# Half norms of the distance matrix carried by ScalarE's bias instead of TensorE transposes

## The chip, the cores and the metric

The kernel runs on one core of one Trainium2 chip. The metric is the device time of one execution in microseconds (us); lower is better. Three runs of the kernel before took 2030.22, 2030.36 and 2030.42 us.

## The reference, cut to what matters

32 independent batches of x (256 nodes x 512 features) go through four residual layers, each followed by a layer norm: an attention layer, a kernel layer, a convolution with adj squared, and a second kernel layer with other weights. The change touches only the two kernel layers, numbered l = 0 and 1 in the code:

```python
z_l = jnp.einsum('bnd,ed->bne', h, W_lang)
z_g = jnp.einsum('bnd,ed->bne', h, W_grav)
v = jnp.einsum('bnd,ed->bne', h, W_V)
...
zn = z_l / jnp.maximum(jnp.linalg.norm(z_l, axis=-1, keepdims=True), EPS)
A_l = jnp.maximum(jnp.einsum('bnd,bmd->bnm', zn, zn), 0.0) * not_eye
sq = jnp.sum(z_g * z_g, axis=-1, keepdims=True)
d2 = jnp.maximum(sq + jnp.swapaxes(sq, -1, -2) - 2.0 * jnp.einsum('bnd,bmd->bnm', z_g, z_g), 0.0)
A_g = jnp.exp(-d2 / (2.0 * sigma * sigma)) * not_eye
...
K = w_l * K_l + (1.0 - w_l) * K_g
out = jnp.einsum('bnm,bmd->bnd', K, v)
```

So a Gaussian of squared distances is needed: the Gram matrix of z_g, less half the squared norm of its row and less half the squared norm of its column. The half norm of the row n is constant along a row; the half norm of the column m has to be laid along the columns.

## The kernel before, in words

All matrix products are in fp32 split into a high and a low part. A batch is two tiles of 128 nodes. Two batches (the sets s = 0 and 1, each with four PSUM banks of its own, `psum0` and `psum1`) are in flight, half a period apart, so that one set's vector work lies under the other's products. The order on each engine is written out by hand in the functions `middle_slot`, `seam_slot` and `last_slot`, one copy per engine; engines wait for one another through semaphores alone, and each runs its list strictly in the written order. For every pair of batches there are two middle slots (some 26.7 us each) and two seam slots (some 33.9 us each), 15 times over, with a start of one more seam slot and an end of two middle slots and the last one. That makes 32 middle slots, 31 seam slots that prepare another batch, and one last slot. In each slot TensorE computes z and the Gram matrices of one set (s), while the other set (r) finishes its kernel layer, goes through layer 2 or the attention layer, and has its normalised x transposed at the slot's end for the next slot.

The kernel layer's steps that the change touches, in the order of the data:

- `gram` (L505) leaves half of the symmetric product in a PSUM bank: kind 0 (language) in bank 3, kind 1 (gravity) in bank 1. `copy_gram` has ScalarE copy the bank to SBUF, and `symmetrise` (L517) adds the transpose of that copy onto the bank with four 128 x 128 transposes that accumulate.
- `gauss_start` (DVE, L1273) takes the diagonals of the copy of kind 1 by two products with the identity, then writes `gbias` (the row's bias for the exponential) and the negative half norms `rnq[1]`, and `spread` (L1245) lays the half norms out as a 128 x 256 matrix.
- `norm_rows` (TensorE), which stands at the beginning of the next slot, makes two transposes (L349) that lay the inverse norms of kind 0 along the columns, and four transposes (L552) that add the half norms of kind 1 onto bank 1. Its end (`dist_done`) releases `gauss`, ScalarE's exponential.
- `values_head` (L531, L532; eight products) and `values_tail` (L538; four products) make v for one tile of nodes; `split_v` rounds it on ScalarE and corrects it on DVE.
- `normalise` finishes a layer norm: tile 0 on DVE (L1118), tile 1 on ScalarE, both behind `norm_shift` (DVE, L1113), which waits for POOL's inverse standard deviation. `transpose_x` (eight transposes, L349) needs both tiles; `split_xt` rounds the transposed x on ScalarE, and the next slot's first product, `project_hi` (L479), waits for the first of those two roundings through `hth_ready`.

ScalarE's operations all have line L724 in the profile, because one helper records them; they are told apart by their tiles. DVE's corrections likewise all have L1024.

Of the kernel before, what the change touches and what calls it, by code (L numbers as in the profile page):

```python
# [42 lines left out]
def gnn_stack(nc, x, adj, wq, wk, bm, w1l, w1g, w1v, w1o, gate1, sigma1, bias2,  # L43
# [9 lines left out]
    with ctx:  # L53
# [144 lines left out]
        vl_ready = sems("vl_ready")  # L198
        mat_ready = sems("mat_ready")
        bc_done = sems("bc_done")  # L200
        dist_done = sems("dist_done")
        masked_ready = sems("masked_ready")
        cos_ready = sems("cos_ready")
        gauss_ready = sems("gauss_ready")
# [126 lines left out]
        def _(pe):  # L331
# [178 lines left out]

            def symmetrise(s, j, l, kind):

                pe.wait_ge(gram_copied[s], j * 4 + (2 * l + kind + 1))
                bank, half = halves(psum[s][:, (3, 1)[kind], :]), halves(M[s][:, (1, 3)[kind], :])
                for n in range(NT):
                    for m in range(NT):
                        last = mm(bank[:, n, m * P:(m + 1) * P], half[:, m, n * P:(n + 1) * P], ident[:],  # L517
                                  is_transpose=True, start=False, stop=(n == NT - 1 and m == NT - 1),
                                  skip_group_check=True)
                last.then_inc(sym_done[s], 1)  # L520
# [19 lines left out]

            def norm_rows(s, j, l, values_in_bank=True):

                pe.wait_ge(mat_ready[s], j * 4 + (2 * l + 1))
                if values_in_bank:
                    pe.wait_ge(vl_ready[s], j * 4 + (2 * l + 1))
                for t in range(NT):
                    last = flip(psum[s][:, 0, t * P:(t + 1) * P], squares(M[s][:, 2, :])[:, t, :])
                last.then_inc(bc_done[s], 1)
                pe.wait_ge(mat_ready[s], j * 4 + (2 * l + 2))
                for n in range(NT):  # L550
                    for t in range(NT):
                        last = mm(halves(psum[s][:, 1, :])[:, n, t * P:(t + 1) * P],  # L552
                                  squares(M[s][:, 2, :])[:, NT + t, :], ident[:], is_transpose=True,
                                  start=False, stop=(n == NT - 1 and t == NT - 1), skip_group_check=True)
                last.then_inc(dist_done[s], 1)

            def transpose_k(s, j, l, lo_next=None):

# [61 lines left out]
            def middle_slot(s, js, l, r, jr):  # L620

                norm_rows(r, jr, 0)
                project_hi(s, js, l, 0, (0, 1, 2, 3))
                project_lo(s, js, l, 0, (0, 1))
                project_lo(s, js, l, 0, (2, 3))
                project_hi(s, js, l, 1, (0, 1))
                transpose_k(r, jr, 0)
                project_lo(s, js, l, 1, (0, 1))
                mix_values(r, jr, 0)
                project_hi(s, js, l, 1, (2, 3))  # L630
                project_lo(s, js, l, 1, (2, 3))
                gram(s, js, l, 0)
                gram(s, js, l, 1)
                symmetrise(s, js, l, 0)
                layer2(r, jr)
                symmetrise(s, js, l, 1)
                values_head(s, l, 0)
                values_tail(s, l, 0)
                values_head(s, l, 1)
                transpose_x(r, jr, 1)  # L640
                values_tail(s, l, 1)

            def seam_slot(s, js, l, r, jr, jn):
# [29 lines left out]
                    sum_rows(r, jn)  # L673
                symmetrise(s, js, l, 0)
                values_head(s, l, 0)
                symmetrise(s, js, l, 1)
                values_tail(s, l, 0)
                values_head(s, l, 1)
                values_tail(s, l, 1)
                if jn is not None:  # L680
                    transpose_x(r, jn, 0)

            def last_slot(s, j, r):

# [37 lines left out]
        def _(act):  # L722
# [114 lines left out]

            def copy_gram(s, j, l, kind):
                act.wait_ge(gram_done[s], j * 4 + (2 * l + kind + 1))
                run(M[s][:, (1, 3)[kind], :], psum[s][:, (3, 1)[kind], :]).then_inc(gram_copied[s], 1)  # L840

            def split_v(s, j, l, n, turn=None, home=None):
                act.wait_ge(v_done[s], j * 4 + (2 * l + (n if turn is None else turn) + 1))
# [1 line left out]

            def gauss(s, j, l):

                act.wait_ge(dist_done[s], j * 2 + (l + 1))
                for n in range(NT):
                    run(halves(M[s][:, 1, :])[:, n, :], halves(psum[s][:, 1, :])[:, n, :], ACT.Exp,  # L850
                        scale=inv_s2[l][:], bias=gbias[s][:, n:n + 1]).then_inc(gauss_ready[s], 1)
# [84 lines left out]
            def seam_slot(s, js, l, r, jr, jn):  # L936
# [22 lines left out]
                    shift_x(r, jn)  # L959
                if jn is not None:  # L960
                    sum_row(r, jn)
                copy_gram(s, js, l, 1)
                if jn is None:
                    last_normalise(r, jr)
                split_v(s, js, l, 0)
                if jn is not None:
                    normalise(r, jn, 0)
                split_v(s, js, l, 1)
                if jn is not None:
                    split_xt(r, jn, 0)  # L970
# [33 lines left out]
        def _(dve):  # L1004
# [236 lines left out]
                low(VL[s][:, n, :], psum[s if home is None else home][:, 2 * n, :],  # L1241
                    VH[s][:, n, :]).then_inc(vl_ready[s], 1)

            def spread(s, kind):
                nc.vector.tensor_copy(  # L1245
                    squares(M[s][:, 2, :])[:, NT * kind:NT * (kind + 1), :],
                    rnq[s][:, kind, :].unsqueeze(2).to_broadcast([P, NT, P])).then_inc(mat_ready[s], 1)

            def squares_l(s, j, l):

                dve.wait_ge(gram_copied[s], j * 4 + (2 * l + 1))
                for n in range(NT):
                    ins = nc.vector.tensor_tensor_reduce(
                        squares(M[s][:, 2, :])[:, n, :], M[s][:, 1, n * (nodes + P):n * (nodes + P) + P], ident[:],
                        2.0, 0.0, ALU.mult, ALU.add, diag[s][:, 0, n:n + 1])
                own(s, j, ins)
                ts(sq_l[s][:], diag[s][:, 0, :], EPS_KERNEL ** 2, None, ALU.max).then_inc(sq_ready[s], 1)  # L1257

            def spread_l(s, j, l):
                dve.wait_ge(rn_ready[s], j * 2 + (l + 1))  # L1260
                spread(s, 0)

            def cosine_start(s, j, l):

# [3 lines left out]

            def gauss_start(s, j, l):

                dve.wait_ge(gram_copied[s], j * 4 + (2 * l + 2))
                for n in range(NT):
                    ins = nc.vector.tensor_tensor_reduce(  # L1273
                        squares(M[s][:, 2, :])[:, 2 + n, :], M[s][:, 3, n * (nodes + P):n * (nodes + P) + P], ident[:],
                        2.0, 0.0, ALU.mult, ALU.add, diag[s][:, 1, n:n + 1])
                own(s, j, ins)
                ts(gbias[s][:], diag[s][:, 1, :], -0.5, inv_s2[l][:], ALU.mult, ALU.mult)
                own(s, j, ts(rnq[s][:, 1, :], diag[s][:, 1, :], -0.5, None, ALU.mult))
                spread(s, 1)

            def kernel_rows(s, j, l):

# [82 lines left out]
            def middle_slot(s, js, l, r, jr):  # L1365
# [16 lines left out]
                split_z(s, js, l, 1, 1)  # L1382
                squares_l(s, js, l)
                split_x2(r, jr)
                spread_l(s, js, l)
                gauss_start(s, js, l)
                norm_stats(r, jr, 2)
                norm_var(r, jr, 2)
                split_v(s, js, l, 0)
# [5 lines left out]
            def seam_slot(s, js, l, r, jr, jn):  # L1395
# [42 lines left out]
                    norm_stats(r, jn, 0)  # L1438
                    norm_var(r, jn, 0)
                spread_l(s, js, l)  # L1440
                split_v(s, js, l, 0)
                if jn is not None:
                    norm_shift(r, jn, 0)
                    normalise(r, jn, 0)
                gauss_start(s, js, l)
                cosine_start(s, js, l)
                if jn is not None:
                    split_xt(r, jn, 0)
# [1 line left out]
            def last_slot(s, j, r):  # L1450
# [10 lines left out]
                split_z(s, j, 1, 1, 1)  # L1461
                last_norm_shift(r, j)
                squares_l(s, j, 1)
                spread_l(s, j, 1)
                gauss_start(s, j, 1)
                cosine_start(s, j, 1)
                kernel_rows(s, j, 1)
                kernel_mix(s, j, 1)
# [106 lines left out]
```

## Time and profile before

| what | value |
|---|---|
| median of three runs | 2030.36 us |
| the profiled execution, whole | 2030.99 us |
| its span, first to last instruction | 2029.2 us |
| TensorE busy (products, PE) | 2000.1 us, 99% of the span |
| TensorE busy (weight loads, PEld) | 1809.8 us, 89% |
| VectorE busy (DVE) | 1664.5 us, 82% |
| ScalarE busy (ACT) | 1054.2 us, 52% |
| granted TensorE clock | 0.998 of full speed |

The profiled execution took 0.63 us more than the median of the runs, and 1.8 us of it lie outside the span. Products are pipelined in the trace, so a product's own duration is longer than the step from its start to the start of the next; a step is read from a group's start to the next group's start, or from the chain.

### The profile page before, as it was taken

The page shows a single profiled execution, that of the slowest core. Times are in us where ns is not written, and L with a number is a line of the kernel's source. Part 1 is how long each engine was busy: PE and PEld are TensorE (multiplying, and loading weights), DVE is VectorE, ACT ScalarE, POOL GpSimd, SP SyncE. Part 2 cuts the span into 40 slices and gives each one's busy share as a digit, 9 for nine tenths or more (in the row PEclk, how much of TensorE's full clock was granted, in tenths as well). Part 3 has the DMA queues.
Part 4 walks back from the last instruction along what each step waited for, and adds up shares of the span by engine and source line. Part 5 has one row for each costly group of instructions (what it writes and reads, how often), then busy time and mean ns, then how long its engine had stood idle before and what let it go on. Part 6 is the DMA issues. An engine that isn't in the chain of part 4 may idle for free.

```text
span 2029.2 us, 34335 instructions
## 1 busy us (share of the span) xinstructions
PE 2000.1 (99%) x13308; PEld 1809.8 (89%) x13308; DVE 1664.5 (82%) x4431; ACT 1054.2 (52%) x1964; POOL 149.4 (7%) x199
## 2 busy tenths in 40 slices
PE   7999999999999999999999999999999999999998
PEld 6889999989989989999989988988999998998987
DVE  5677878888788888878888787888878888887886
ACT  5545546455554645546455554645545454554643
POOL 0000010100001000010100001000010100001010
PEclk9999999999999999999999999999999999999999
DMA  4100010000001000010000001000000000001000
GB/s 146 52 11 12 1 42 1 12 32 12 32 1 42 1 11 32 1 42 1 31 13 11 32 1 42 1 11 32 12 32 1 32 11 11 32 1 43 1 11 32
DMA packets 23667, 44.67 MB, mean 22 GB/s; under 512 B 2640, under 2 KB 2896, under 8 KB 23504
## 3 DMA queue, kind: packets, MB, share of 16 engines
q1 hardware_dynamic: 23504, 42.48, 6.2%
q8 instruction: 105, 1.72, 0.4%
q14 instruction: 58, 0.48, 0.1%
HBM read 25.70 MB, written 16.78 MB: 21 GB/s over the span
## 4 chain that ended last, share of the span: by engine, by line
PE 94%; DVE 4%; ACT 1%; issue 1%; DMA 0%; SPq 0%; POOLq 0%; POOL 0%; DVEq 0%; ACTq 0%
PE psum L505 12%; PE psum L490 12%; PE psum L341 11%; PE psum L349 8%; PE psum L479 8%; PE psum L480 8%; PE psum L431 6%; PE psum L538 5%; PE psum L345 5%; PE psum L532 4%; PE psum L531 4%; PE psum L435 3%; PE psum L517 3%; PE psum L587 1%; PE psum L594 1%; PE psum L588 1%
## 5 line engine op out<-in xcount | busy, mean ns | idle before, releaser
L1024 DVE TENSOR_TENSOR zs<-psum,zs 128x512 fp32r<-128x512 f32 (+1 forms) x456 | 265.6, 609 | 84.8 <-ACT zs L724 81.4
L724 ACT ACTIVATE zs<-psum 128x512 fp32r<-128x512 f32 (+1 forms) x456 | 233.3, 535 | 163.5 <-PE psum L490 107.0
L505 PE MATMUL psum<-xs,zs 128*128 128x256 f32 x2048 | 268.3, 284 | 0.0
L505 PEld LDWEIGHTS psum<-xs,zs 128*128 128x128 f32 x2048 | 256.1, 191 | 2.4
L724 ACT ACTIVATE vs<-psum 128x512 fp32r<-128x512 f32 x128 | 75.9, 593 | 270.1 <-PE psum L538 268.0
L349 PE MATMUL psum<-ident,full 128*128 128x128 f32 x1348 | 188.5, 276 | 10.2 <-DMA full<-in_L_gnn_wk_dram 5.0
L349 PEld LDWEIGHTS psum<-ident,full 128*128 128x128 f32 x1348 | 150.7, 141 | 47.4 <-DVE full L1118 31.7
L724 ACT ACTIVATE full<-psum 128x512 f32<-128x512 f32 x160 | 91.7, 593 | 157.6 <-PE psum L349 109.4
L431 PE MATMUL psum<-vs,zs 128*128 128x512 f32 x512 | 141.5, 398 | 1.6 <-ACT vs L724 1.6
L341 PE MATMUL psum<-vs,zs 128*128 128x512 f32 x512 | 139.0, 393 | 1.1 <-DVE vs L1024 1.1
L1100 DVE BATCH_NORM_STATS2 stats<-full 128x6 f32<-128x512 f32 x192 | 129.8, 690 | 4.4
L1516 POOL TENSOR_TENSOR rnq<-sq_l,minus_half 128x2 f32<-128x2 f32 x64 | 60.0, 937 | 889.1 <-DVE sq_l L1257 889.1
L1024 DVE TENSOR_TENSOR vs<-psum,vs 128x512 fp32r<-128x512 f32 x128 | 87.7, 685 | 35.0 <-ACT vs L724 35.0
L1502 POOL TENSOR_TENSOR rstd<-veps,minus_half 128x2 f32<-128x2 f32 x96 | 66.2, 689 | 598.0 <-DVE veps L1108 598.0
L431 PEld LDWEIGHTS psum<-vs,zs 128*128 128x128 f32 x512 | 91.7, 188 | 19.5 <-ACT vs L724 2.0
L1024 DVE TENSOR_TENSOR xs<-psum,xs 128x512 fp32r<-128x512 f32 x128 | 82.4, 685 | 32.0 <-ACT xs L724 32.0
L341 PEld LDWEIGHTS psum<-vs,zs 128*128 128x128 f32 x512 | 91.3, 188 | 17.7 <-ACT zs L724 1.3
L724 ACT ACTIVATE vs<-full 128x512 fp32r<-128x512 f32 x128 | 80.0, 633 | 47.8 <-DVE full L1186 46.9
L531 PE MATMUL psum<-w1vo_hi,xs 128*128 128x512 f32 x256 | 103.0, 402 | 0.0
L531 PE MATMUL psum<-w0vo_hi,xs 128*128 128x512 f32 x256 | 103.0, 402 | 0.0
L724 ACT ACTIVATE full<-full,mix 128x256 f32<-128x256 f32 x128 | 58.2, 502 | 83.8 <-DVE full L1298 83.8
L532 PE MATMUL psum<-w1vo_lo,xs 128*128 128x512 f32 x256 | 100.4, 392 | 0.0
(210 smaller groups left out, 5135.4 us busy)
## 6 DMA issues: line engine op xcount, KB each, us to landing
full<-in_x_dram SPq DMA_DIRECT2D x32, 512.0 KB, 4.1
out_dram<-full SPq DMA_DIRECT2D x31, 512.0 KB, 3.0
full<-in_L_gnn_W_lang_dram SPq DMA_DIRECT2D x2, 1024.0 KB, 5.3
full<-in_L_gnn_W_grav_dram SPq DMA_DIRECT2D x2, 1024.0 KB, 6.8
full<-in_L_gnn_W_O_dram SPq DMA_DIRECT2D x2, 1024.0 KB, 5.6
full<-in_L_gnn_W_V_dram SPq DMA_DIRECT2D x2, 1024.0 KB, 5.1
out_dram<-full SPq DMA_DIRECT2D x2, 256.0 KB, 2.0
full<-in_adj_dram SPq DMA_DIRECT2D x1, 256.0 KB, 2.6
```

Of the source, the lines that this page charges most:

```text
L341: mm(dst, a, b, start=(n == 0), stop=False)
L349: return mm(dst, src, ident[:], is_transpose=True, start=True, stop=True)
L431: mm(psum[s][:, bank, :], y[s][:, t, o * P:(o + 1) * P], ATH[s][t], start=(t == 0 and y is YTH), stop=False)
L479: mm(project_bank(s, kind, e), top, HTH[s][:, d, :], start=(d == 0 and e % 2 == 0), stop=False)
L480: mm(project_bank(s, kind, e), wl[:, d, cols], HTH[s][:, d, :], start=False, stop=False)
L490: last = mm(project_bank(s, kind, e), wh[:, d, cols], HTL[s][:, d, :], start=False, stop=(e % 2 == 1 and d == FT - 1))
L505: last = mm(halves(bank)[:, n, :], y[:, e, n * P:(n + 1) * P], HTH[s][:, e, :], start=(y is ZH[s][kind] and e == 0 and n == 0), stop=(y is ...
L531: mm(bank, xh, wh, start=(i == 0), stop=False)
L532: mm(bank, xh, wl, start=False, stop=False)
L724: return nc.scalar.activation(dst, src, func, **kw)
L1024: return tt(dst, src, plain(hi), ALU.subtract)
L1100: own_later(s, nc.vector.bn_stats(stats[s][:, n, :], src))
```

## The change

Ahead of its rows: the negative half norms no longer go through TensorE. They enter as a per-partition bias in ScalarE's copy of the Gram bank of kind 1, so that the transpose of the copy (which `symmetrise` makes anyway) carries them to the columns. The copy is therefore made in two halves, one for each tile of nodes, each with its own bias column, and it waits for the half norms, which DVE now takes from the PSUM bank itself. The four transposes L552, the second spreading on DVE and the semaphore `dist_done` go; `gauss` waits for the second symmetrising. The second symmetrising moves later in TensorE's lists, `copy_gram` of kind 1 moves later in ScalarE's seam slot, and `gauss_start` earlier in DVE's lists.

```diff
@@ symmetrise (TensorE)
-                pe.wait_ge(gram_copied[s], j * 4 + (2 * l + kind + 1))
+                pe.wait_ge(gram_copied[s], j * 6 + (3 * l + 2 * kind + 1))
@@ norm_rows (TensorE)
                 last.then_inc(bc_done[s], 1)
-                pe.wait_ge(mat_ready[s], j * 4 + (2 * l + 2))
-                for n in range(NT):
-                    for t in range(NT):
-                        last = mm(halves(psum[s][:, 1, :])[:, n, t * P:(t + 1) * P],
-                                  squares(M[s][:, 2, :])[:, NT + t, :], ident[:], is_transpose=True,
-                                  start=False, stop=(n == NT - 1 and t == NT - 1), skip_group_check=True)
-                last.then_inc(dist_done[s], 1)
@@ middle_slot (TensorE)
                 layer2(r, jr)
+                values_head(s, l, 0)
                 symmetrise(s, js, l, 1)
-                values_head(s, l, 0)
                 values_tail(s, l, 0)
@@ seam_slot (TensorE)
                 values_head(s, l, 0)
-                symmetrise(s, js, l, 1)
                 values_tail(s, l, 0)
                 values_head(s, l, 1)
                 values_tail(s, l, 1)
                 if jn is not None:
                     transpose_x(r, jn, 0)
+                symmetrise(s, js, l, 1)
@@ copy_gram (ScalarE)
-                run(M[s][:, (1, 3)[kind], :], psum[s][:, (3, 1)[kind], :]).then_inc(gram_copied[s], 1)
+                if kind == 0:
+                    run(M[s][:, 1, :], psum[s][:, 3, :]).then_inc(gram_copied[s], 1)
+                    return
+                act.wait_ge(half_ready[s], j * 2 + (l + 1))
+                for n in range(NT):
+                    run(halves(M[s][:, 3, :])[:, n, :], halves(psum[s][:, 1, :])[:, n, :], ACT.Identity,
+                        bias=rnq[s][:, 1, n:n + 1]).then_inc(gram_copied[s], 1)
@@ gauss (ScalarE)
-                act.wait_ge(dist_done[s], j * 2 + (l + 1))
+                act.wait_ge(sym_done[s], j * 4 + (2 * l + 2))
@@ seam_slot (ScalarE)
-                copy_gram(s, js, l, 1)
                 if jn is None:
                     last_normalise(r, jr)
                 split_v(s, js, l, 0)
                 if jn is not None:
                     normalise(r, jn, 0)
+                copy_gram(s, js, l, 1)
                 split_v(s, js, l, 1)
@@ gauss_start (DVE)
-                dve.wait_ge(gram_copied[s], j * 4 + (2 * l + 2))
+                dve.wait_ge(gram_done[s], j * 4 + (2 * l + 2))
...
-                own(s, j, ts(rnq[s][:, 1, :], diag[s][:, 1, :], -0.5, None, ALU.mult))
-                spread(s, 1)
+                ts(rnq[s][:, 1, :], diag[s][:, 1, :], -0.5, None, ALU.mult).then_inc(half_ready[s], 1)
@@ middle_slot and last_slot (DVE)
+                gauss_start(s, js, l)
                 spread_l(s, js, l)
-                gauss_start(s, js, l)
@@ seam_slot (DVE)
                 spread_l(s, js, l)
-                split_v(s, js, l, 0)
+                gauss_start(s, js, l)
                 if jn is not None:
                     norm_shift(r, jn, 0)
                     normalise(r, jn, 0)
-                gauss_start(s, js, l)
+                split_v(s, js, l, 0)
                 cosine_start(s, js, l)
```

TensorE's list at the end of a seam slot and the beginning of the next slot, before (set 1 is s, set 0 is r; the words in brackets are the semaphores that a row waits for):

```order
L538 MATMUL psum1<-w1vo_hi,xs1 128x512 x4
L349 MATMUL psum0<-ident,full0 128x128 [waits cur0_ready0]
L349 MATMUL psum0<-ident,full0 128x128 x3
L349 MATMUL psum0<-ident,full0 128x128 [waits cur1_ready0]
L349 MATMUL psum0<-ident,full0 128x128 x3
L349 MATMUL psum1<-ident,full1 128x128 [waits vl_ready1,mat_ready1]
L349 MATMUL psum1<-ident,full1 128x128
L552 MATMUL psum1<-ident,full1 128x128 [waits mat_ready1]
L552 MATMUL psum1<-ident,full1 128x128 x3
L479 MATMUL psum0<-xs0,w0l_lo 128x256 [waits hth_ready0]
```

The same place in the changed kernel:

```order
L538 MATMUL psum1<-w1vo_hi,xs1 128x512 x4
L349 MATMUL psum0<-ident,full0 128x128 [waits cur0_ready0]
L349 MATMUL psum0<-ident,full0 128x128 x3
L349 MATMUL psum0<-ident,full0 128x128 [waits cur1_ready0]
L349 MATMUL psum0<-ident,full0 128x128 x3
L517 MATMUL psum1<-ident,full1 128x128 [waits gram_copied1]
L517 MATMUL psum1<-ident,full1 128x128 x3
L349 MATMUL psum1<-ident,full1 128x128 [waits vl_ready1,mat_ready1]
L349 MATMUL psum1<-ident,full1 128x128
L479 MATMUL psum0<-xs0,w0l_lo 128x256 [waits hth_ready0]
```

The four transposes of the half norms are gone, and the four of the second symmetrising, which stood ahead of the first `values_tail`, stand between the transposes of x and those of the inverse norms.

ScalarE's list in the same seam slot, before, from `sum_row` to the rounding of the transposed x:

```order
L724 ACTIVATE full0<-psum0 128x512 [waits rb_done0]
L724 ACTIVATE full1<-psum1 128x512 [waits gram_done1]
L724 ACTIVATE vs1<-psum1 128x512 [waits v_done1]
L724 ACTIVATE full0<-full0,shift0,rstd0 128x512 [waits shift_ready0]
L724 ACTIVATE vs1<-psum1 128x512 [waits v_done1]
L724 ACTIVATE xs0<-psum0 128x512 [waits ht_done0] x2
```

And in the changed kernel:

```order
L717 ACTIVATE full0<-psum0 128x512 [waits rb_done0]
L717 ACTIVATE vs1<-psum1 128x512 [waits v_done1]
L717 ACTIVATE full0<-full0,shift0,rstd0 128x512 [waits shift_ready0]
L717 ACTIVATE full1<-psum1,rnq1 128x256 [waits half_ready1,gram_done1]
L717 ACTIVATE full1<-psum1,rnq1 128x256
L717 ACTIVATE vs1<-psum1 128x512 [waits v_done1]
L717 ACTIVATE xs0<-psum0 128x512 [waits ht_done0] x2
```

The copy of kind 1 has moved from behind `sum_row` to behind the normalising of x's tile 1, has become two instructions, and stands two places ahead of the rounding that the next slot's first product waits for.

DVE's list in a seam slot, before, behind the layer norm's variance (here set 0 is s and set 1 is r):

```order
L1245 COPY full0<-rnq0 128x256 [waits rn_ready0]
L1024 TENSOR_TENSOR vs0<-psum0,vs0 128x512 [waits vh_ready0]
L1113 SCALAR_TENSOR_TENSOR shift1<-mv1,rstd1 128x2 [waits rstd_ready1]
L1118 TENSOR_SCALAR full1<-full1,mv1,rstd1 128x512
L1273 ISA full0,diag0<-full0,ident 128x128 [waits gram_copied0]
```

And in the changed kernel:

```order
L1255 COPY full0<-rnq0 128x256 [waits rn_ready0]
L1269 ISA full0,diag0<-psum0,ident 128x128 [waits gram_done0]
L1269 ISA diag0 128x1
L1269 ISA full0,diag0<-psum0,ident 128x128
L1269 ISA diag0 128x1
L1273 TENSOR_SCALAR gbias0<-diag0,inv_s20 128x2 [waits dve_link0]
L1274 TENSOR_SCALAR rnq0<-diag0 128x2
L1112 SCALAR_TENSOR_TENSOR shift1<-mv1,rstd1 128x2 [waits rstd_ready1]
L1117 TENSOR_SCALAR full1<-full1,mv1,rstd1 128x512
L1023 TENSOR_TENSOR vs0<-psum0,vs0 128x512 [waits vh_ready0]
```

`gauss_start` and the correction of v have changed places around the shift and the normalising of x, and the diagonals are read from the PSUM bank.

## Rows read from the trace of the kernel before

**Rows 1.** The profile's page: engines' busy time, and the chain that ended last by engine.

```profile
PE 2000.1 (99%) x13308; PEld 1809.8 (89%) x13308; DVE 1664.5 (82%) x4431; ACT 1054.2 (52%) x1964; POOL 149.4 (7%) x199
...
PE 94%; DVE 4%; ACT 1%; issue 1%; DMA 0%; SPq 0%; POOLq 0%; POOL 0%; DVEq 0%; ACTq 0%
```

**Rows 2.** The chain by time, a middle slot's end: start us, us, what.

```profile
996.49 0.47 DVE full L1118
...
997.00 1.09 PE psum L349 x8
998.09 0.94 PE psum L538 x4
999.03 0.22 PE psum L349 x2
999.25 0.44 PE psum L552 x4
999.68 0.12 PE psum L479
```

**Rows 3.** Timeline, a seam slot's end: start us, us, engine, line, op, tiles.

```profile
1090.87 0.69 POOL L1502 TENSOR_TENSOR rstd<-veps,minus_half 128x2 f32<-128x2 f32 x1 [6.72 <-DVE veps L1108]
1090.90 0.68 DVE L1024 TENSOR_TENSOR vs<-psum,vs 128x512 fp32r<-128x512 f32 x1
...
1091.17 1.07 PE L538 MATMUL psum<-w0vo_hi,xs 128*128 128x512 f32 x4
1091.59 0.16 DVE L1113 SCALAR_TENSOR_TENSOR shift<-mv,rstd 128x2 f32<-128x2 f32 x1
1091.67 0.54 DVE L1118 TENSOR_SCALAR full<-full,mv,rstd 128x512 f32<-128x512 f32 x1
1091.79 0.81 ACT L724 ACTIVATE full<-full,shift,rstd 128x512 f32<-128x512 f32 x1 [1.66 <-DVE shift L1113]
1092.13 0.28 DVE L1273 CUSTOM_DVE_ANT_0 full<-full,ident 128x128 f32<-128x128 f32 x1
...
1092.27 1.31 PE L349 MATMUL psum<-ident,full 128*128 128x128 f32 x10
...
1092.51 0.58 ACT L724 ACTIVATE vs<-psum 128x512 fp32r<-128x512 f32 x1
...
1092.80 0.16 DVE L1278 TENSOR_SCALAR rnq<-diag 128x2 f32<-128x2 f32 x1
...
1093.18 1.09 ACT L724 ACTIVATE xs<-psum 128x512 fp32r<-128x512 f32 x2
...
1093.42 0.60 PE L552 MATMUL psum<-ident,full 128*128 128x128 f32 x4
...
1093.83 0.39 PE L479 MATMUL psum<-xs,w0l_lo 128*128 128x256 f32 x1
```

**Rows 4.** Groups by line and shape: busy us, mean ns of one, idle before.

```profile
L552 PE MATMUL psum<-ident,full 128*128 128x128 f32 x256 | 38.4, 273 | 0.0
...
L724 ACT ACTIVATE zs<-psum 128x256 fp32r<-128x256 f32 x128 | 38.5, 377 | 4.3 <-PE psum L345 4.3
L724 ACT ACTIVATE full<-psum,gbias,inv_s 128x256 f32<-128x256 f32 x128 | 65.3, 566 | 2.4 <-PE psum L552 1.4
...
L1287 DVE SCALAR_TENSOR_TENSOR full<-psum,rnq,full 128x256 f32<-128x256 f32 x128 | 56.2, 476 | 0.6 <-PE psum L349 0.6
L1298 DVE SCALAR_TENSOR_TENSOR full<-full,adj_off 128x256 f32<-128x256 f32 x128 | 49.4, 423 | 2.3
```

**Rows 5.** Timeline of the same middle slot: the half norms, their user's place, the rounding.

```profile
990.27 0.16 DVE L1278 TENSOR_SCALAR rnq<-diag 128x2 f32<-128x2 f32 x1
...
993.99 1.07 PE L538 MATMUL psum<-w0vo_hi,xs 128*128 128x512 f32 x4
...
997.91 1.09 ACT L724 ACTIVATE xs<-psum 128x512 fp32r<-128x512 f32 x2 [0.57 <-PE psum L349]
```

**Rows 6.** Timeline of the seam slot behind a middle slot: the attention's chain.

```profile
1035.27 0.22 DVE L1181 TENSOR_SCALAR dq<-qk,qmax 128x4 f32<-128x4 f32 x1
...
1035.80 0.20 ACT L724 ACTIVATE a_col<-dq 128x4 f32<-128x4 f32 x1
...
1045.42 1.29 ACT L724 ACTIVATE vs<-full 128x512 fp32r<-128x512 f32 x2 [0.58 <-DVE full L1186]
...
1046.11 1.20 PE L431 MATMUL psum<-vs,zs 128*128 128x512 f32 x4
```

More of the change, by code:

```diff
@@ L200, in gnn_stack @@
         bc_done = sems("bc_done")
-        dist_done = sems("dist_done")
+        half_ready = sems("half_ready")
         masked_ready = sems("masked_ready")
@@ L541, in norm_rows @@
             def norm_rows(s, j, l, values_in_bank=True):
-                pe.wait_ge(mat_ready[s], j * 4 + (2 * l + 1))
+                pe.wait_ge(mat_ready[s], j * 2 + (l + 1))
                 if values_in_bank:
@@ L1242, in split_v @@
                     VH[s][:, n, :]).then_inc(vl_ready[s], 1)
[L1244 to L1247, printed above, removed]
             def squares_l(s, j, l):
-                dve.wait_ge(gram_copied[s], j * 4 + (2 * l + 1))
+                dve.wait_ge(gram_copied[s], j * 6 + (3 * l + 1))
                 for n in range(NT):
@@ L1260, in spread_l @@
                 dve.wait_ge(rn_ready[s], j * 2 + (l + 1))
-                spread(s, 0)
+                nc.vector.tensor_copy(
+                    squares(M[s][:, 2, :])[:, 0:NT, :],
+                    rnq[s][:, 0, :].unsqueeze(2).to_broadcast([P, NT, P])).then_inc(mat_ready[s], 1)
             def cosine_start(s, j, l):
@@ L1269, in gauss_start @@
             def gauss_start(s, j, l):
-                dve.wait_ge(gram_copied[s], j * 4 + (2 * l + 2))
+                dve.wait_ge(gram_done[s], j * 4 + (2 * l + 2))
                 for n in range(NT):
                     ins = nc.vector.tensor_tensor_reduce(
-                        squares(M[s][:, 2, :])[:, 2 + n, :], M[s][:, 3, n * (nodes + P):n * (nodes + P) + P], ident[:],
+                        squares(M[s][:, 2, :])[:, 2 + n, :], psum[s][:, 1, n * (nodes + P):n * (nodes + P) + P], ident[:],
                         2.0, 0.0, ALU.mult, ALU.add, diag[s][:, 1, n:n + 1])
@@ L1463, in last_slot @@
                 squares_l(s, j, 1)
+                gauss_start(s, j, 1)
                 spread_l(s, j, 1)
-                gauss_start(s, j, 1)
                 cosine_start(s, j, 1)
```

## The prediction

> **What bounds the kernel now.** I read the page first: TensorE is busy 99% of the span, and 94% of the chain that ended last is its own [rows 1]. So a TensorE instruction taken out is worth its step, wherever nothing else is late. Then I looked along the chain for the places where another engine is on it. In a middle slot DVE's normalising of x's tile 0 is on it, and TensorE's transposes of x start as it ends [rows 2]. The timeline of a seam slot's end shows two such places [rows 3]: the transposes of x (L349, 1092.27) begin 0.06 us behind the end of the normalising (1091.67 + 0.54 = 1092.21), and the next slot's first product (L479, 1093.83) begins 0.05 us behind the end of the first rounding of the transposed x (1093.18 + 0.60 = 1093.78; two of them take 1.09, so one takes 0.60 and the next begins 0.49 on). In between stand the four transposes that the change removes, from 1093.42 on; they end at 1093.86. TensorE and the vector engines arrive there together: the transposes lie beside a wait that is as long.
>
> **What the removal is worth.** L552 has 256 instructions, four in each of 64 places [rows 4]. In the chain four of them are 0.44 us [rows 2]; their busy time, 38.4 us, counts the pipelining twice. 64 x 0.44 = 28.2 us is the whole of TensorE's work that goes. The other removals (DVE's second spreading, one semaphore) are not on the chain, and get no price.
>
> *Behind the 32 middle slots* nothing new is late. The half norms were written at 990.27 + 0.16 and come a little earlier now; the second symmetrising, in its new place, is wanted at 993.99 - 0.44 = 993.55 [rows 5], which leaves three us for two copies of about half a us. Its move within the slot changes nothing ahead of the first `values_tail`, whose end starts the chain to the normalising. The first rounding of the transposed x ends at 997.91 + 0.60 = 998.51 [rows 5], and the next slot's first product would now be wanted at 999.68 - 0.44 = 999.24 [rows 2]: 0.7 us to spare. So 0.44 each. One limit lies further on: where a seam slot follows (15 times), the attention's work on ScalarE and DVE has no slack. TensorE begins the second half of the aggregation at 1046.11, as ScalarE's rounding for it ends (1045.42 + 0.63 = 1046.05) [rows 6]. That chain runs from `a_col` at 1035.80, which follows TensorE's transposes by way of ScalarE's queue, but also needs `dq`, ready at 1035.27 + 0.22 = 1035.49 from DVE's own queue. I take `dq` as not moving, so the chain gains 0.31 at most. Together: 16 x 0.44 behind the first middle slot of each pair, 15 x 0.31 behind the second, 0.44 into the last slot and 0.44 inside it: 7.04 + 4.65 + 0.88 = 12.6 us gained.
>
> **What the move costs in a seam slot** (31 times). All in the clock of rows 3, where what comes ahead of POOL's inverse deviation is unchanged.
>
> 1. DVE: `gauss_start` now stands where the correction of v stood, at 1090.90. From its first diagonal (1092.13) to the half norms (1092.80) are 0.67 us, and the next small instruction follows 0.08 later (as 1091.59 to 1091.67): 0.75. The shift begins at 1091.65, not 1091.59, so 0.06 later; earlier it can't be, as POOL ends at 1091.56. The diagonals are read from PSUM now; no row has that. The nearest pair is L1287 from PSUM, 476 ns, and L1298 from SBUF, 423 [rows 4], where the first also reads a column operand: between 0 and 0.05 us each. I take 0, and 0.11 for both as the upper bound.
> 2. ScalarE: tile 1's normalising begins at 1091.85 and holds the engine 0.72 us (1091.79 to 1092.51): until 1092.57.
> 3. The two half copies stand next. They don't wait for the half norms (ready at about 1091.8) but for their place in the queue. Their price has no row: 128 x 256 from PSUM with one column operand. Without an operand it is 377 ns, with two 566 [rows 4]; consecutive ones overlap by some 0.10. I take the middle, a step of 0.37; the bounds are 0.28 and 0.47. They end the queue's hold at 1093.31.
> 4. The second rounding of v, 0.49: 1093.80. Only then comes the rounding of the transposed x, 0.62 us behind its 1093.18, and the first product behind it: 1094.45 in place of 1093.83.
>
> The Trainium skill has a figure for step 3 (ScalarE: Activation LUTs, What ACT_TABLE_LOAD costs): 186 ns + 0.833 ns an element, 93 more for each pointer operand, 93 of overlap. By it a half copy steps 0.40 us, an estimate from that page; the sum would be 1.9 us more, and no run here shows it yet.
>
> TensorE itself meets three waits there in place of one of 0.16 us (four products of the last `values_tail` are 0.94 us in the chain [rows 2], from 1091.17 to 1092.11 here, and the transposes begin at 1092.27): about 0.7 ahead of the transposes of x (TensorE is there 0.44 earlier, the data 0.06 later), 0.2 ahead of the second symmetrising (the second copy ends at 1092.57 + 0.37 + 0.47 = 1093.41), and 0.3 ahead of the first product. That is some 1.1 us of waiting more for 0.44 us of work less. Behind a waiting `copy_gram` stand on ScalarE the rounding of v, that of the transposed x, and the next slot's exponential; DVE's correction of the transposed x waits for ScalarE in turn. All of them slide by the same 0.62, so nothing in the next slot gives it back. 31 x 0.62 = 19.2 us lost.
>
> **Sum.** 19.2 - 12.6 = 6.6 us slower. Against the profiled execution's 2030.99 that is 2037.6; it stood 0.63 above the median of the runs, so on the median it is 2030.4 + 6.6 = 2037.0. Less than 0.2% (4.1 us) is what a measurement of this kernel can tell from no change.
>
> **Rivals.**
>
> *TensorE's work decides (faster).* If the rounding of the transposed x were not late in the seam slots, they too would gain. For it: 94% of the chain. Against it: the roundings' end 0.05 us ahead of L479. It decides from the point where the two copies and the rounding of v fit between 1092.57 and 1093.18, that is if they took 0.6 us and not 1.2; the full gain is 28.2 us, 2002. Partly so, with half copies that cost next to nothing beyond the first's latency (shift 0.1 us), 31 x 0.1 = 3.1 against 12.6: 2021. The Trainium skill (Perfetto Trace Analysis, Identifying the Most-Contended Engine) says to optimise the engine with the highest occupancy first, but to judge TensorE's headroom by its weight loads rather than by its busy time. The trace has 89% for these against 99%, so the 99% leave room for waits at the seams; the page alone would favour this rival.
>
> *Gain and loss cancel (same).* With copies of 0.28 us the shift is 0.44: 31 x 0.44 = 13.6 against 12.6, or against 14.5 if the attention's chain moves with TensorE: 2029.5 to 2031.4.
>
> *The middle slots give nothing, or the seams lose more (much slower).* With copies of 0.47 and slower diagonals the shift is 0.91: 28.2 - 12.6, 2046. If the middle slots' gain is also lost to another chain, 19.2 alone: 2049.6.
>
> **How the numbers follow.** Forecast (2034.5 to 2042): 0.52. Cancelling (2026.3 to 2034.5): 0.20. Faster: 0.12. Much slower (over 2042): 0.16. The range for all, from the bound of the shift's steps and leaving out most of the faster case: 2027 to 2046. Slower by over 0.2%: 0.68; within: 0.18; faster: 0.14 (a little of the cancelling case falls there).
>
> **What would show it.** At a seam slot's end the transposes of x should begin 1.6 us after the start of the last `values_tail` and not 1.1 as now, ScalarE should run normalising, two half copies, one rounding of v and the rounding of the transposed x without a gap, and L479 should begin 0.05 us behind the first of these roundings, after a wait on TensorE. TensorE's busy time should fall by some 28 us or more while the span grows. A middle slot should be 0.44 us shorter. I am wrong if the half copies step well under 0.3 us, if L479 is released by something else, or if a middle slot is as long as before.

## The result, and the profile after

The changed kernel took 2038.35 us (median of six runs, 2038.08 to 2039.40) against 2030.29 for the kernel before: a ratio of 1.0041, 95% interval 1.0029 to 1.0053. That is 8.1 us slower, where 2037.0 us and 6.6 us slower were forecast. The span of the profiled execution went from 2029.2 to 2036.5 us. The page of the changed kernel, the lines that answer to [rows 1]:

```profile
PE 1985.9 (98%) x13052; PEld 1783.2 (88%) x13052; DVE 1643.5 (81%) x4367; ACT 1065.0 (52%) x2028; POOL 149.6 (7%) x199
...
PE 81%; DVE 10%; ACT 5%; issue 4%; DMA 0%; SPq 0%; POOLq 0%; POOL 0%; DVEq 0%; ACTq 0%
```

TensorE has 256 instructions less and waits more. Its share of the chain that ended last fell from 94% to 81%, and 13 points went to DVE, ScalarE and the gaps between them. What its weight loads waited for (us in all, times, longest) names the places. In the changed kernel:

```profile
PEld psum L349 <- DVE full L1117: 47.2, 63, 1.0
PEld psum L479 <- ACT xs L717: 11.2, 32, 0.7
PEld psum L517 <- ACT full L717: 8.1, 31, 0.3
...
PEld psum L341 <- issue: 5.0, 16, 0.4
```

In the kernel before, where L517 is not among the waits:

```profile
PEld psum L349 <- DVE full L1118: 31.7, 63, 0.6
...
PEld psum L479 <- ACT xs L724: 0.7, 1, 0.7
PEld psum L341 <- issue: 0.4, 1, 0.4
```

The first three rows of the changed kernel are the three waits of a seam slot's end: for x's normalising (15.5 us more), for the rounding of the transposed x (10.5 more) and for the half copies (8.1), 34 us together. The timeline of such an end in the changed kernel, which answers to [rows 3]:

```profile
1094.70 0.28 DVE L1269 CUSTOM_DVE_ANT_0 full<-psum,ident 128x128 f32<-128x128 f32 x1
...
1095.45 0.15 DVE L1112 SCALAR_TENSOR_TENSOR shift<-mv,rstd 128x2 f32<-128x2 f32 x1
1095.52 0.54 DVE L1117 TENSOR_SCALAR full<-full,mv,rstd 128x512 f32<-128x512 f32 x1
1095.64 0.81 ACT L717 ACTIVATE full<-full,shift,rstd 128x512 f32<-128x512 f32 x1 [2.17 <-DVE shift L1112]
...
1096.12 1.09 PE L349 MATMUL psum<-ident,full 128*128 128x128 f32 x8 [0.56 <-DVE full L1117]
1096.36 0.82 ACT L717 ACTIVATE full<-psum,rnq 128x256 f32<-128x256 f32 x2
...
1097.08 0.59 ACT L717 ACTIVATE vs<-psum 128x512 fp32r<-128x512 f32 x1
1097.23 0.66 PE L517 MATMUL psum<-ident,full 128*128 128x128 f32 x4
1097.55 1.09 ACT L717 ACTIVATE xs<-psum 128x512 fp32r<-128x512 f32 x2
...
1098.21 0.39 PE L479 MATMUL psum<-xs,w0l_lo 128*128 128x256 f32 x1
```

On ScalarE the normalising, the two half copies, the rounding of v and the rounding of the transposed x follow one another without a gap. The weight loads of the same stretch show the next slot's first product released by that last rounding (1097.55 + 0.60 = 1098.15):

```profile
1098.20 0.19 PEld L479 LDWEIGHTS psum<-xs,w0l_lo 128*128 128x128 f32 x1 [0.34 <-ACT xs L717]
```

To see where the time went I take the time from a slot's first L479 to the next slot's first L479, mean over all slots of a kind, from the traces. A and B are the first and second middle slot of a pair, C and D the two seam slots behind them. (In e4, e5 and e8, two lines longer at this point, the same product is L481.)

| kernel | A (16) | B (16) | C (15) | D (15) |
|---|---|---|---|---|
| before | 26.75 | 26.72 | 33.79 | 33.92 |
| changed | 26.26 | 26.23 | 34.73 | 34.55 |
| early copies (e1) | 26.25 | 26.23 | 34.16 | 33.97 |
| half norms late (e2) | 26.30 | 26.28 | 35.24 | 35.05 |
| third copy (e3) | 26.29 | 26.28 | 35.08 | 34.92 |
| tile 3 first (e4) | 26.29 | 26.28 | 34.49 | 34.50 |
| both moves (e5) | 26.28 | 26.27 | 33.93 | 33.95 |
| symmetrising back (e6) | 26.26 | 26.26 | 34.15 | 33.97 |
| transposes back (e7) | 26.69 | 26.69 | 34.46 | 34.53 |
| normalising first (e8) | 25.93 | 25.92 | 33.95 | 33.95 |

A middle slot gained 0.49 us, a D slot lost 0.63, and a C slot lost 0.94: 0.31 more than D. (Two of the 15 D slots, the tenth and the twelfth, are 0.17 and 0.32 us longer than the others, in e1, e5 and e7 much the same, and the other 13 lost 0.60; what holds these two is not known.) C's extra 0.31 is the row `L341 <- issue` above: one of its 16 places, 0.4 us at the start of the program, is there before the change too, and the other 15 are 0.3 us each where a C slot's `adj_x` begins. "issue" means that the profile names no releaser; in the code `adj_x` waits there for the semaphore `gauss_ready` of ScalarE's exponential. ScalarE's and TensorE's rows there, in the changed kernel:

```profile
1030.54 1.01 ACT L717 ACTIVATE full<-psum,gbias,inv_s 128x256 f32<-128x256 f32 x2
...
1031.66 0.30 PEld L341 LDWEIGHTS psum<-adj_rhs_hi,xs 128*128 128x128 f32 x2 [0.30 <-issue]
1031.69 0.48 PE L341 MATMUL psum<-adj_rhs_hi,xs 128*128 128x258 f32 x2
```

The exponential of the middle slot's distances ends at 1031.55, and `adj_x`, which overwrites its bank, starts 0.14 us later. In the kernel before the exponential ended at 1028.30 and the load for the same product ran from 1028.48, without a wait:

```profile
1027.29 1.01 ACT L724 ACTIVATE full<-psum,gbias,inv_s 128x256 f32<-128x256 f32 x2
...
1028.48 0.31 PEld L341 LDWEIGHTS psum<-adj_rhs_hi,xs 128*128 128x128 f32 x2
```

### The profile page after: what moved, and what is told of

It is laid out like the page before. It is cut to its first block, busy times and chain, and to the rows that moved or that the text cites. A ratio compares the mean times of both kernels' runs of the same rounds, so it can differ in the third digit from the quotient of the medians.

```text
span 2036.5 us, 33887 instructions
## 1 busy us (share of the span) xinstructions
PE 1985.9 (98%) x13052; PEld 1783.2 (88%) x13052; DVE 1643.5 (81%) x4367; ACT 1065.0 (52%) x2028; POOL 149.6 (7%) x199
## 4 chain that ended last, share of the span: by engine, by line
PE 81%; DVE 10%; ACT 5%; issue 4%; DMA 0%; SPq 0%; POOLq 0%; POOL 0%; DVEq 0%; ACTq 0%
PE psum L505 12%; PE psum L490 12%; PE psum L341 11%; PE psum L479 8%; PE psum L480 7%; PE psum L349 6%; PE psum L431 6%; PE psum L345 5%; PE psum L538 3%; PE psum L435 3%; ACT full L717 2%; DVE full L1223 2%; DVE stats L1099 2%; ACT vs L717 2%; PE psum L532 2%
## 5 line engine op out<-in xcount | busy, mean ns | idle before, releaser
L349 PE MATMUL psum<-ident,full 128*128 128x128 f32 x1348 | 193.8, 276 | 25.8 <-DVE full L1117 17.4
L349 PEld LDWEIGHTS psum<-ident,full 128*128 128x128 f32 x1348 | 151.9, 141 | 63.4 <-DVE full L1117 47.2
L341 PE MATMUL psum<-vs,zs 128*128 128x512 f32 x512 | 138.0, 391 | 1.1 <-DVE vs L1023 1.1
L717 ACT ACTIVATE full<-psum 128x512 f32<-128x512 f32 x96 | 56.9, 592 | 153.6 <-PE psum L349 109.9
L341 PEld LDWEIGHTS psum<-vs,zs 128*128 128x128 f32 x512 | 91.4, 188 | 16.8 <-ACT zs L717 1.3
L717 ACT ACTIVATE full<-full,shift,rstd 128x512 f32<-128x512 f32 x64 | 52.2, 815 | 98.2 <-DVE shift L1112 98.2
```

The source lines that it names most:

```text
L341: mm(dst, a, b, start=(n == 0), stop=False)
L349: return mm(dst, src, ident[:], is_transpose=True, start=True, stop=True)
L717: return nc.scalar.activation(dst, src, func, **kw)
```

## The experiments

The theory that they test: the seams lose because the half copies stand in ScalarE's list ahead of the rounding of the transposed x, and the middle slots' gain is partly given back in the C slots at the exponential. The rivals: TensorE's new place for the second symmetrising; DVE's new order as such; TensorE's work counting everywhere; and, for the C slots, the attention's chain as predicted. Differences to the changed kernel are differences of the distances to the kernel before on the same chip.

**e1, early copies in the seam slots.** DVE and ScalarE alone are moved:

```diff
@@ seam_slot (DVE)
                     sum_squares(r, jn)
+                gauss_start(s, js, l)
+                if jn is not None:
                     scale_agg(r, jn)
...
                 spread_l(s, js, l)
-                gauss_start(s, js, l)
@@ seam_slot (ScalarE)
                     sum_row(r, jn)
+                copy_gram(s, js, l, 1)
...
                     normalise(r, jn, 0)
-                copy_gram(s, js, l, 1)
```

> The changed kernel, with two moves in the seam slots alone: DVE's gauss_start goes behind sum_squares, into the 1.6 us in which DVE waits for ScalarE's sum_row, and ScalarE's two half copies go back behind sum_row. TensorE's lists stay those of the changed kernel. Queue theory (the seams lose because the half copies stand in ScalarE's list ahead of the rounding of the transposed x): the rounding waits for the transposes alone again, the 0.62 us of each of 31 seams come back, 19 us: about 2019. Rival (the seams lose because the second symmetrising stands behind the transposes of x in TensorE's list): no change, about 2038.

Measured: 2020.79 us, ratio 0.9952 (0.9939 to 0.9964), 18.1 us faster than the changed kernel. D came back from 34.55 to 33.97, C from 34.73 to 34.16, and C kept its extra: it is still 0.37 us longer than in the kernel before, D 0.05. The timeline of e1 at a seam's end:

```profile
1080.26 0.60 ACT L717 ACTIVATE full<-psum 128x512 f32<-128x512 f32 x1 [3.52 <-PE psum L349]
...
1080.77 0.84 ACT L717 ACTIVATE full<-psum,rnq 128x256 f32<-128x256 f32 x2
...
1086.66 1.09 PE L349 MATMUL psum<-ident,full 128*128 128x128 f32 x8 [0.51 <-DVE full L1117]
1086.90 0.58 ACT L717 ACTIVATE vs<-psum 128x512 fp32r<-128x512 f32 x1
...
1087.57 1.09 ACT L717 ACTIVATE xs<-psum 128x512 fp32r<-128x512 f32 x2
1087.59 0.60 PE L517 MATMUL psum<-ident,full 128*128 128x128 f32 x4
```

The copies lie six us ahead of the end, the rounding begins 0.91 us behind the transposes' start as in the kernel before (1093.18 - 1092.27) and not 1.43 as in the changed one (1097.55 - 1096.12). TensorE's lists are those of the changed kernel, so the place of the second symmetrising is not what cost the time.

**e2, the half norms late.**

```diff
@@ seam_slot (DVE)
                 spread_l(s, js, l)
-                gauss_start(s, js, l)
+                split_v(s, js, l, 0)
                 if jn is not None:
                     norm_shift(r, jn, 0)
                     normalise(r, jn, 0)
-                split_v(s, js, l, 0)
+                gauss_start(s, js, l)
```

> The changed kernel, with DVE's list of the seam slots put back: the correction of v ahead of the shift, gauss_start behind the normalising of x. ScalarE's and TensorE's lists stay those of the changed kernel. Queue theory: the half norms now come some 0.5 us behind the normalising on ScalarE, the half copies wait for them, and what stands behind them slides by about 0.47 us more in 31 seams: 14 to 15 us slower than the changed kernel, about 2053. Rival (the loss comes of gauss_start standing ahead of DVE's normalising): 0.06 us earlier in each seam, about 2036.

Measured: 2055.12 us, ratio 1.0120 (1.0105 to 1.0136), 16.2 us slower than the changed kernel, 0.50 more in each C and D slot. ScalarE waits for the half norms and TensorE for the copies:

```profile
1104.83 0.16 DVE L1274 TENSOR_SCALAR rnq<-diag 128x2 f32<-128x2 f32 x1
...
1105.09 0.84 ACT L717 ACTIVATE full<-psum,rnq 128x256 f32<-128x256 f32 x2 [0.46 <-DVE rnq L1274]
...
1105.98 0.66 PE L517 MATMUL psum<-ident,full 128*128 128x128 f32 x4 [0.59 <-ACT full L717]
1106.29 1.09 ACT L717 ACTIVATE xs<-psum 128x512 fp32r<-128x512 f32 x2
```

So DVE's order as such is not the loss: `gauss_start` ahead of the normalising is the better of the two places behind the variance. What stands in ScalarE's queue behind the copies pays for every delay of theirs.

**e3, a third half copy** into a scratch area ahead of the two:

```diff
@@ copy_gram (ScalarE)
                 act.wait_ge(half_ready[s], j * 2 + (l + 1))
+                run(halves(M[s][:, 2, :])[:, 1, :], halves(psum[s][:, 1, :])[:, 0, :], ACT.Identity,
+                    bias=rnq[s][:, 1, 0:1])
                 for n in range(NT):
```

> The changed kernel, with one more half copy of the same form on ScalarE ahead of the two (its result goes to a scratch area and is not used). Queue theory: a step of 0.37 us more ahead of the rounding of the transposed x in 31 seams, nothing in the middle slots, where three us are free: 11 us slower, about 2050. By the figure of the Trainium skill (0.40 us a step) 12.4 us, about 2051. Rival (the place of the second symmetrising on TensorE decides): less than 4 us slower.

Measured: 2051.31 us, ratio 1.0100 (1.0086 to 1.0114), 12.4 us slower than the changed kernel: 0.35 to 0.37 in each C and D slot, 0.02 to 0.05 in the middle ones. The seams' part is 31 x 0.36 = 11.2 us, as the queue theory had it. That the whole comes to the 12.4 of the other figure is no evidence for that figure: the rest lies in the middle slots, which e2 leaves as they were and which are 0.03 to 0.05 longer there too, and at the start and end of the program. So the price is that of the copy's step where it stands ahead of the rounding, and nothing that can be told from the variation between traces where three us are free.

**e4, tile 3 of `adj_x` first.**

```diff
-TILE_ORDER = (1, 2, 0, 3)
+TILE_ORDER = (3, 1, 2, 0)
@@ adj_x (TensorE)
+                    if t == 3:
+                        pe.wait_ge(masked_ready[s], j * 2)
                     if t == 1:
                         pe.wait_ge(gauss_ready[s], j * 4)
@@ split_adj_x (DVE)
-                lo(0)
                 lo(1)
+                lo(2)
...
-                lo(2)
+                lo(0)
                 lo(3)
```

> The changed kernel, with the tiles of adj_x taken in the order 3, 1, 2, 0 in place of 1, 2, 0, 3 (on TensorE, ScalarE and DVE), so that the first of them doesn't wait for ScalarE's exponential; it waits for DVE's masking instead, which is long done. Theory (behind a middle slot TensorE's 0.44 us are partly given back where adj_x waits for the exponential, 0.31 us in 15 seams): 2.7 to 4.7 us faster than the changed kernel, 2034 to 2036. Rival, as predicted (they are given back at the attention's chain alone): no change, 2038.

Measured: 2035.59 us, ratio 1.0023 (1.0014 to 1.0032), 3.3 us faster than the changed kernel. By the times alone this is not clear (the intervals of the two kernels' ratios overlap); the traces show it. A C slot is 0.24 us shorter, and the wait `L341 <- issue` fell from 5.0 us in 16 places to 0.4 in one. The waits with no named releaser, in e4:

```profile
PEld psum L349 <- issue: 7.2, 15, 5.0
...
PEld psum L341 <- issue: 0.4, 1, 0.4
```

and the first of these rows in the changed kernel:

```profile
PEld psum L349 <- issue: 5.1, 2, 5.0
```

So the exponential is what took the second middle slots' gain back. With the wait gone `adj_x` begins 0.36 us earlier in a C slot (mean of 15, from the traces), and the next place takes 0.10 of that: four transposes (`transpose_k`) 8.6 us into the slot, whose loads now wait 0.15 to 0.16 us, the 13 new places of `L349 <- issue`, one to a slot. The code has them wait for DVE's last correction of `adj_x`; that this is the releaser was not tested. The attention's chain, where the prediction had put the limit, shows no new wait.

**e5, both moves**: the edits of e1 and e4 together.

> The two moves in the seam slots of the first experiment together with the tile order 3, 1, 2, 0 of the fourth. Theory (two separate places, ScalarE's list at a seam's end and the exponential ahead of adj_x): the gains add up, 18 us and 3.3 us against the changed kernel, about 2017. Rival (both remove the same wait): about 2020.

Measured: 2017.86 us, ratio 0.9938 (0.9924 to 0.9951), 20.8 us faster than the changed kernel, where 18.1 + 3.3 = 21.4 is the sum; the 0.6 between them is within the intervals. The C slots say the same: 0.57 shorter with e1, 0.24 with e4, 0.80 with both. The two losses are separate.

**e6, the second symmetrising back**: e1, and in TensorE's seam slots

```diff
                 values_head(s, l, 0)
+                symmetrise(s, js, l, 1)
                 values_tail(s, l, 0)
...
                     transpose_x(r, jn, 0)
-                symmetrise(s, js, l, 1)
```

> The first experiment's kernel, with the second symmetrising of the seam slots put back ahead of the first values_tail on TensorE. Queue theory: TensorE waits about 1 us ahead of the transposes of x, so four transposes there cost nothing, and behind them the rounding of the transposed x is what the next slot's first product waits for, 0.05 us or less before TensorE is free: 2018.5 to 2021, no change. Rival (the symmetrising's place behind the transposes of x costs its 0.44 us in each of 31 seams): 13.6 us faster than the first experiment, about 2007.

Measured: 2021.09 us, ratio 0.9954 (0.9942 to 0.9967), like e1's 2020.79, with seam slots of the same length. Four transposes change places and only the waits move. The weight loads' waits of e6:

```profile
PEld psum L349 <- DVE full L1117: 31.2, 63, 0.5
PEld psum L479 <- ACT xs L717: 15.8, 32, 0.7
```

and of e1:

```profile
PEld psum L349 <- DVE full L1117: 45.8, 63, 1.0
...
PEld psum L479 <- ACT xs L717: 0.7, 1, 0.7
```

What TensorE waits less for x's normalising, it waits more for the rounding behind it. The place of those transposes in a seam slot costs nothing either way.

**e7, four transposes back in `norm_rows`**, writing to a part of the bank that nobody reads:

```diff
@@ norm_rows (TensorE)
+                if values_in_bank:
+                    for t in (0, 1, 0, 1):
+                        flip(psum[s][:, 0, (t + 2) * P:(t + 3) * P], squares(M[s][:, 2, :])[:, t, :])
                 for t in range(NT):
```

> The changed kernel, with four transposes put back in norm_rows ahead of its two, as many and as large as the removed ones; they write to a part of the bank that nobody reads, so no result changes. Theory (a transpose costs its step only where TensorE is the last to arrive): 0.45 to 0.49 us behind the 16 first middle slots of a pair, 0.15 to 0.18 behind 15 second ones, where the wait for the exponential covers the rest, and 0.1 in 31 seams, where the wait of 0.34 us for the rounding covers it: 12 to 14 us slower than the changed kernel, about 2052. Rival (TensorE's work counts everywhere): 63 x 0.44, 28 us slower, about 2066.

Measured: 2048.67 us, ratio 1.0090 (1.0076 to 1.0103), 10.0 us slower than the changed kernel, not 28. In lengths of slots A and B took 0.43 and 0.46 more, C gave back 0.27, and D did not change (34.53 against 34.55). These lengths run from first product to first product, so a delay at both ends of a slot doesn't show in them. The end of a seam slot in e7, to be read against that of the changed kernel above:

```profile
1102.70 1.09 ACT L720 ACTIVATE xs<-psum 128x512 fp32r<-128x512 f32 x2
1102.77 0.69 PEld L349 LDWEIGHTS psum<-ident,full 128*128 128x128 f32 x6
1102.88 0.82 PE L349 MATMUL psum<-ident,full 128*128 128x128 f32 x6
...
1103.45 0.36 PE L479 MATMUL psum<-xs,w0l_lo 128*128 128x256 f32 x1
```

The first product begins 0.75 us behind the start of the rounding, and 0.66 in the changed kernel (1098.21 - 1097.55); the means over the seam slots are the same. So the rounding's wait had room for some three quarters of the four transposes, as expected, and the last 0.09 delays TensorE. In the waits of e7 the row of the rounding is back at 0.7 us, once, and that of `adj_x` at 0.4:

```profile
PEld psum L479 <- ACT xs L720: 0.7, 1, 0.7
PEld psum L341 <- issue: 0.4, 1, 0.4
```

What the four transposes cost shows in the time from the start of one slot's rounding of the transposed x to that of the next (mean over the slots of a kind, from the traces):

| kernel | A | B | C | D |
|---|---|---|---|---|
| changed | 25.82 | 26.23 | 35.17 | 34.55 |
| transposes back (e7) | 25.91 | 26.69 | 35.24 | 34.53 |

The transposes at the beginning of a slot stand behind the slot before it. They cost 0.46 us behind an A slot (in B), 0.07 behind a B slot (in C, where the wait for the exponential covers the rest), nothing behind a C slot (in D, where `adj_x` begins 0.10 earlier behind the first product and so takes the 0.09 up) and 0.09 behind a D slot (in A). The expectation was too high behind B (0.15 to 0.18) and behind C (0.1). This is the removal's worth measured by itself: the whole step only behind the first middle slots, next to nothing elsewhere.

**e8, normalising first in the middle slots**: e5, and in DVE's middle slots

```diff
-                split_v(s, js, l, 0)
                 norm_shift(r, jr, 2)
                 normalise(r, jr, 2)
+                split_v(s, js, l, 0)
                 cosine_start(s, js, l)
```

> The kernel of both moves, with DVE's shift and normalising of x ahead of the correction of v in the middle slots. In the kernel before, TensorE waits there for the normalising, 0.5 us by its weight loads, some 0.3 us by its products, and the correction of v (0.69 us) stands ahead of it on DVE though nothing needs it before the next slot's norm_rows. If that wait is the middle slots' last one, 0.3 us in each of 32: 10 us faster than both moves, about 2008. Rival (POOL's inverse deviation comes as late as the correction ends, or the rounding of the transposed x takes the wait's place): no change, 2017 to 2018.

Measured: 2007.39 us, ratio 0.9888 (0.9871 to 0.9904), 23 us faster than the kernel before and 10.2 faster than e5. The middle slots are 0.35 us shorter and the seam slots as long as in e5. The wait of the weight loads for x's normalising went from this in e5

```profile
PEld psum L349 <- DVE full L1119: 45.9, 63, 1.0
```

to this in e8:

```profile
PEld psum L349 <- DVE full L1119: 29.1, 31, 1.0
```

That is, from the 32 middle slots it is gone, and only the 31 seam slots are left with it.

## Why the prediction was right

**The removal is worth its step only where TensorE arrives last.** Right, and shown by e7: 0.44 was taken behind the first middle slots and 0.46 measured there; 0 was taken behind the seam slots, where e7 has 0 and 0.09; the second middle slots follow below. The middle slots themselves became 0.49 us shorter; the 0.05 above the transposes was not separated.

**DVE's step (1).** Right: the shift begins 0.75 us behind the first diagonal (1094.70 to 1095.45), as summed. The price of the diagonals from PSUM, bounded between 0 and 0.05 us each, was 0. Groups by line and shape of the changed kernel, the diagonals and the half copies (busy us, mean ns):

```profile
L1269 DVE CUSTOM_DVE_ANT_0 full<-psum,ident 128x128 f32<-128x128 f32 x128 | 31.7, 285 | 0.6 <-PE psum L505 0.6
...
L717 ACT ACTIVATE full<-psum,rnq 128x256 f32<-128x256 f32 x128 | 53.2, 465 | 58.7 <-DVE rnq L1274 58.7
```

In the kernel before the same diagonals, from SBUF, took as long:

```profile
L1273 DVE CUSTOM_DVE_ANT_0 full<-full,ident 128x128 f32<-128x128 f32 x128 | 31.8, 285 | 0.1
```

**ScalarE's steps (2 to 4).** Right: a half copy takes 465 ns and two of them 0.82, a step of 0.36 where 0.37 stood in the sum. The figure from the Trainium skill (ScalarE: Activation LUTs, What ACT_TABLE_LOAD costs) gives, as an estimate, 493 ns and a step of 0.40; the trace has less, and e3's slots put a third copy at 0.35 to 0.37. A D slot lost 0.63 where 0.62 was summed, and e1 gives 18.1 us back where 31 x 0.62 = 19.2 stood. The three waits on TensorE, 1.1 us more for each seam, are 34 us in the rows of the weight loads, as 31 x 1.1.

**The term that was mis-sized: 15 x 0.31 for the second middle slots.** The prediction had the attention's chain take back 0.13 of their gain. The runs showed another place, earlier in the same slot and dearer: ScalarE's exponential ahead of `adj_x`, 0.31 a slot by the wait, of which e4 recovers 0.24. The kernel before already had its row (1027.29 above): the exponential ended 0.18 us ahead of the load that needs it, so a gain of 0.44 to 0.49 could not be kept. This made the loss 15 x 0.18 = 2.7 us larger than the sum. The middle slots' 0.05 more in 32 places (1.6 us) and 0.8 us ahead of the first seam slot went the other way. Neither was foreseen, and the 0.8 can't safely be put down to the change, which edits nothing ahead of that slot: its first product starts at 91.85 us in the kernel before, at 91.04 in the changed kernel, and between 90.7 and 91.6 in e1, e2, e3, e6 and e7, which edit nothing there either. That the sum came so near is in part luck; its large terms, the copies' 31 x 0.62 and the first middle slots' 0.44, are not. The profiled span: 31 x 0.63 + 15 x 0.31 = 24.2 lost, 16 x 0.49 + 16 x 0.50 + 0.8 + 0.4 (the end) = 17.0 gained, 7.2 net, against 7.3 between the two spans. (The medians are 8.1 apart, as the profiled execution of the kernel before took 0.7 us more than the median of its six runs.)

**What would show it.** The order on ScalarE and the release of L479 came as said. The transposes of x begin 1.63 us after the start of the last `values_tail` (1094.49 in the same timeline, to 1096.12), as said. Wrong was that TensorE's busy time would fall by 28 us or more: it fell by 14.2. A likely reason, which no run tested, is that a product's own duration reaches into the wait behind it, so that a part of each new wait counts as busy. The sizes fit: the products ahead of the new waits last 0.27 to 0.28 us and step 0.11 to 0.12, which hides some 0.16 of each, an estimate of (2 x 31 + 15) x 0.16 = 12.3 of the missing 14.0 us.

**The rivals.** That TensorE's work decides everywhere would have been 2002 us; e7 speaks against it. The cancelling case needed half copies of 0.28 us; they took 0.36. In the much slower case the shift should read 0.62 + 2 x 0.10 + 0.11 = 0.93 and not 0.91, 0.6 us more in the total; nothing else hung on it. The Trainium skill's rule (Perfetto Trace Analysis, Identifying the Most-Contended Engine) to judge TensorE's headroom by its weight loads was the better guide: at 88% of the span after the change and 89% before, they left room for waits that the 99% did not show.

## What to carry to other kernels

A removed instruction is worth its step only where its engine is the last to arrive; look, stage by stage, at how far behind the next releaser is, and take no more than that distance: 0.44 was to be had behind the first middle slots, and at most 0.18 behind the second ones. Where an edit puts new work into a strictly ordered queue, sum up all that stands in that queue between it and the next instruction which the bound engine waits for: here 0.36 us each for two copies, none of them waiting for its own data, cost more than the transposes they replaced. The same work in a stretch where both queues are idle (e1) kept the gain, and the next wait in each stage (the exponential, the normalising) was then the next thing worth moving.

## What the runs showed of the hardware that was not expected

The diagonal products on DVE take 285 ns from PSUM and 285 from SBUF; the 0.05 us between the nearest rows of the kernel before (L1287 and L1298) was therefore not a price of PSUM that this operation pays too. TensorE's four transposes, 0.43 us, put ahead of a wait of 0.34 us at the seam slots' ends (e7) filled the wait and delayed the first product by the remaining 0.09. Whether that counts is settled in the next slot: behind the C slots it vanished where `adj_x` waits for ScalarE, behind the D slots it stayed.
